# Cross-attention: keys scored and mixed by pairs of tiles, with the maxima of the next batch entry spread over the scores

### What is the reference?

```python
Q = (x_q @ W_Q + b_Q).reshape(B, L, H, dk).transpose(0, 2, 1, 3)
K = (x_k @ W_K + b_K).reshape(B, S, H, dk).transpose(0, 2, 1, 3)
V = (x_v @ W_V + b_V).reshape(B, S, H, dk).transpose(0, 2, 1, 3)
scores = jnp.einsum('bhld,bhsd->bhls', Q, K) / jnp.sqrt(jnp.float32(dk))
attn = jax.nn.softmax(scores, axis=-1)
ctx = jnp.einsum('bhls,bhsd->bhld', attn, V)
```

### What does the change do?

The table now goes by pairs of tiles. For each pair TensorE runs the units ahead of the first tile, its scores, the units ahead of the second tile, its scores, then a list of units, and then mixes both tiles. No tile is scored ahead of its pair any more. Most pairs have two maxima ahead of each tile and two behind the scores. The unit that turns the maxima now comes behind the last values. ScalarE takes both exponentials of a pair and then evacuates the pair's units.

```diff
-BESIDE_TILES = [
-    ([], []),
-    ([], keys_unit(0, 0) + keys_unit(1, 0) + values_unit(2)),
-    (maxima(0, 0, 2), maxima(0, 2, 4)),
-    ([], keys_unit(0, 1) + keys_unit(1, 1) + values_unit(5)),
-    (maxima(0, 4, 6), maxima(0, 6, 8)),
-    (maxima(1, 0, 2), keys_unit(0, 2) + keys_unit(1, 2) + values_unit(8)),
...
-    (maxima(3, 4, 6), maxima(3, 6, 8) + values_unit(9, 10)),
-    ([], [("row",)] + values_unit(11, 12)),
+PAIRS_OF_TILES = [
+    ([0, 1], [[], []],
+     keys_unit(0, 0) + keys_unit(1, 0) + values_unit(0, 1)),
+    ([2, 3], [maxima(0, 0, 2), maxima(0, 2, 4)],
+     maxima(0, 4, 6) + keys_unit(0, 1) + keys_unit(1, 1) + values_unit(2)),
+    ([4, 5], [maxima(0, 6, 8), maxima(1, 0, 2)],
+     maxima(1, 2, 4) + keys_unit(0, 2) + keys_unit(1, 2) + values_unit(3, 4)),
+    ([6, 7], [maxima(1, 4, 6), maxima(1, 6, 8)],
+     maxima(2, 0, 2) + keys_unit(0, 3) + keys_unit(1, 3) + values_unit(5)),
+    ([8, 9], [maxima(2, 2, 4), maxima(2, 4, 6)],
+     maxima(2, 6, 8) + values_unit(6, 7) + values_unit(8)),
+    ([10, 11], [maxima(3, 0, 2), maxima(3, 2, 4)],
+     maxima(3, 4, 6) + values_unit(9, 10)),
+    ([12], [maxima(3, 6, 8)],
+     values_unit(11, 12) + [("row",)]),
 ]
...
             def attend(b, par, ahead):
-                for t in range(NT):
+                for tiles, before, after in BESIDE:
+                    for t, units in zip(tiles, before):
+                        if ahead:
+                            for u in units:
+                                unit(b + 1, 1 - par, u)
+                        score(b, par, t)
                     if ahead:
-                        for u in BESIDE[t][0]:
+                        for u in after:
                             unit(b + 1, 1 - par, u)
-                    if t + 1 < NT:
-                        score(b, par, t + 1)
-                    if ahead:
-                        for u in BESIDE[t][1]:
-                            unit(b + 1, 1 - par, u)
-                    mix(b, par, t)
-                if ahead:
-                    score(b + 1, 1 - par, 0)
+                    for t in tiles:
+                        mix(b, par, t)
```

More of the change, by code:

```diff
@@ L320, in maxima @@
     return [("max", pair, c) for pair in PAIRS[first:last]]
-BESIDE_TILES = [
-    ([], []),
-    ([], keys_unit(0, 0) + keys_unit(1, 0) + values_unit(2)),
-    (maxima(0, 0, 2), maxima(0, 2, 4)),
-    ([], keys_unit(0, 1) + keys_unit(1, 1) + values_unit(5)),
-    (maxima(0, 4, 6), maxima(0, 6, 8)),
-    (maxima(1, 0, 2), keys_unit(0, 2) + keys_unit(1, 2) + values_unit(8)),
[L332 to L336, removed]
-    (maxima(3, 4, 6), maxima(3, 6, 8) + values_unit(9, 10)),
-    ([], [("row",)] + values_unit(11, 12)),
+PAIRS_OF_TILES = [
[13 more added lines that the diff above has]
+     values_unit(11, 12) + [("row",)]),
 ]
-UNITS = [unit for before, after in BESIDE_TILES for unit in before + after]
+UNITS = [unit for tiles, before, after in PAIRS_OF_TILES for unit in sum(before, []) + after]
 NU = len(UNITS)
@@ L346 @@
 BESIDE = []
[L347 to L350, removed]
+upto = 0
+for tiles, before, after in PAIRS_OF_TILES:
+    places = []
+    for units in before + [after]:
+        places.append(list(range(upto, upto + len(units))))
+        upto += len(units)
+    BESIDE.append((tiles, places[:-1], places[-1]))
 K_UNITS = [u for u in range(NU) if UNITS[u][0] == "k"]
@@ L548, in attend @@
             def attend(b, par, ahead):
-                for t in range(NT):
[L550 to L556, removed]
+                for tiles, before, after in BESIDE:
+                    for t in tiles:
+                        n = b * NT + t
+                        slot = (par * NT + t) % 2
+                        rows = TILES[t][1]
+                        act.wait_ge(scores_ready, n + 1)
+                        act.wait_ge(probs_used, n + 1)
+                        nc.scalar.activation(probs[slot][0:rows, :], scores[slot][0:rows, :], ACT.Exp,
+                                             scale=1.0 / HD ** 0.5).then_inc(exp_done, 1)
                     if ahead:
-                        for u in BESIDE[t][0] + BESIDE[t][1]:
+                        for u in after:
                             unit(b + 1, 1 - par, u)
@@ L588, in unit @@
                     else:
-                        wait_evacuated(pe, b - 1, min(u + len(UNITS) - WORK_BANKS, NU - 1))
+                        former = u + len(UNITS) - WORK_BANKS
+                        wait_evacuated(pe, b - 1, former if former < NU else former - WORK_BANKS)
                 if kind == "k":
@@ L680, in _ @@
                 unit(0, 0, u)
-            score(0, 0, 0)
             for b in range(batches):
```

### What does the profiler show before the change?

One profiled execution on the slowest core, in us unless ns is written; L12 is line 12 of the kernel. 1 busy time (PEld: TensorE's weight loads), 2 busy tenths in 40 slices (PEclk: granted clock), 3 DMA queues, 4 the chain that ended last, 5 costly groups with the idle time before them and its releaser, 6 DMA issues. The chain is left out here.

```text
span 2564.5 us, 65064 instructions
## 1 busy us (share of the span) xinstructions
PE 2352.4 (92%) x28672; PEld 1870.3 (73%) x28672; DVE 1561.1 (61%) x2661; ACT 1143.1 (45%) x1605; POOL 875.0 (34%) x637
## 2 busy tenths in 40 slices
PE   4899999999999999999999997867999999399994
PEld 2788888888888888888888885533444446389994
DVE  3455555555655556555555542275988886578885
ACT  2244444444444444444444443453444442155561
POOL 1222122221222212213122112033988884145551
PEclk9899999999999999999999998967555557599997
DMA  2111111111111111111111103004322120456664
GB/s 77 33 37 51 30 51 36 36 52 30 49 38 36 51 30 50 38 36 52 30 49 38 35 15 96 1 5 150 83 62 61 52 53 17 142 194 224 212 215 143
DMA packets 128333, 172.24 MB, mean 67 GB/s; under 512 B 17409, under 2 KB 108545, under 8 KB 127890
## 3 DMA queue, kind: packets, MB, share of 16 engines
q1 hardware_dynamic: 118242, 151.41, 19.6%
q0 software_dynamic: 4416, 12.06, 1.4%
q10 hardware_dynamic: 5392, 4.59, 0.6%
HBM read 128.05 MB, written 23.20 MB: 59 GB/s over the span
## 5 line engine op out<-in xcount | busy, mean ns | idle before, releaser
L453 POOL TENSOR_TENSOR ctx_lo<-ctx_whole,ctx_hi 128x768 fp32r<-128x768 f32 (+1 forms) x128 | 231.4, 1808 | 1120.4 <-DVE ctx_hi L476 1120.4
L493 DVE TENSOR_REDUCE max_part<-work 128x1 f32<-128x384 f32 (+1 forms) x1024 | 531.2, 568 | 80.4 <-PE work L619 62.9
L555 ACT ACTIVATE probs<-scores 128x1024 f32<-128x1024 f32 (+1 forms) x416 | 424.8, 1027 | 123.5 <-PE scores L644 123.5
L488 DVE SCALAR_TENSOR_TENSOR keys_lo<-work,bk,keys_hi 128x384 fp32r<-128x384 f32 (+1 forms) x256 | 162.5, 635 | 446.3 <-ACT keys_hi L535 446.3
L1150 POOL TENSOR_TENSOR xn_T<-delta_rep,xn 128x1024 f32<-128x1024 f32 x128 | 299.4, 2361 | 79.3 <-ACT xn L1167 36.8
L535 ACT ACTIVATE keys_hi<-work,bk 128x384 fp32r<-128x384 f32 (+1 forms) x256 | 152.5, 596 | 376.3 <-PE work L599 376.3
L638 PE MATMUL scores<-q_hi,keys_hi 64*128 64x256 f32 (+1 forms) x1664 | 273.3, 291 | 0.0
L658 PE MATMUL acc<-probs,values 128*17 128x64 f32 x13312 | 266.7, 220 | 7.0 <-ACT probs L555 7.0
L619 PE MATMUL work<-keys_hi,q_hi 64*128 64x384 f32 (+1 forms) x1024 | 256.4, 405 | 13.3 <-POOL q_lo L444 6.7
L638 PE MATMUL scores<-q_lo,keys_hi 64*128 64x256 f32 (+1 forms) x1664 | 262.1, 277 | 0.0
L638 PE MATMUL scores<-q_hi,keys_lo 64*128 64x256 f32 (+1 forms) x1664 | 262.0, 277 | 0.0
(11 more groups left out here) (230 smaller groups left out, 4908.5 us busy)
## 6 DMA issues: line engine op xcount, KB each, us to landing
xs<-in_w_T SPq DMA_DIRECT2D x46, 1024.0 KB
ctx_whole<-in_ctx_T SPq DMA_DIRECT2D x96, 384.0 KB, 3.2
delta_rep<-delta SPq DMA_DIRECT2D x256, 64.0 KB, 2.0
ctx_whole<-in_ctx_T SPq DMA_DIRECT2D x32, 449.0 KB, 3.4
scratch_mixed<-mixed ACTq DMA_DIRECT2D x32, 128.0 KB, 2.0
mixed_b<-scratch_mixed SPq DMA_DIRECT2D x4, 1024.0 KB, 13.4
scratch_z<-z SPq DMA_DIRECT2D x16, 256.0 KB, 2.4
zg<-scratch_z SPq DMA_DIRECT2D x16, 256.0 KB, 3.1
```

Source lines behind the costliest of these rows:

```text
L453: nc.gpsimd.tensor_tensor(ctx_lo[c][:, :, 0:n], s.ctx_whole[c % 2][:, :, 0:n], ctx_hi[c][:, :, 0:n].bitcast(F32), ALU.subtract).then_inc(l ...
L488: nc.vector.scalar_tensor_tensor(keys_lo[par][:, m, start:start + n], bank[:, 0:n], s.bk[:, m:m + 1], keys_hi[par][:, m, start:start + n]. ...
L493: nc.vector.reduce_max(max_part[par][:, place(pair), c:c + 1], bank[:, 0:CHUNKS[c][1]], AX) \
L555: nc.scalar.activation(probs[slot][0:rows, :], scores[slot][0:rows, :], ACT.Exp, scale=1.0 / HD ** 0.5).then_inc(exp_done, 1)
```

### What were the times without the change?

| what | value |
|---|---|
| median of 3 runs | 2565.3 us (2561.39 to 2565.88) |
| the profiled execution's own time | 2566.25 us |
| span of the profile | 2564.5 us |
| TensorE busy over the span | 2352.4 us (92%) |
| TensorE busy from 600 to 1100 us (inside the attention) | 496.22 of 500 us, granted clock 1.00 |
| VectorE, ScalarE busy from 600 to 1100 us | 277.00 us, 237.37 us |
| TensorE's waits for other engines from 600 to 1100 us | 2.0 us for probabilities, 0.3 us for keys |
| exponential of one tile on ScalarE (L555), mean | 1027 ns |

### Faster or slower?

Change in run time: -3.3%.

The kernel after takes 2480.74 us (median of 4 runs, 2471.59 to 2485.04) against 2565.59 us for the kernel before (median of 4, 2561.39 to 2866.02): a ratio of 0.967, interval 0.9647 to 0.9694, 85 us less. The execution of 2866.02 us is a slow run, which the ratio leaves out.

The account below looks back on a forecast made before the run. The prediction took TensorE's own stream to bound the attention: 62 us saved by fewer row changes, less about 9 us of waiting and 3 to 4 us in the last entry, net 50 us faster, 2515 us (2495 to 2545, 8 in 10).

Parts of the forecast that it names:

- main term: In the attention, fewer changes between matmuls of 64 and 128 rows: 2 us for each of 31 entries, 62 us saved.
- the sum: 62 us saved, less about 9 us of waiting and 3 to 4 us in the last entry: net 50 us faster.
- TensorE sets the pace: In the attention, TensorE is busy 496 of 500 us at full clock, so only its own stream can give time.
- Fewer round trips, 2 us per entry, 62 us: Stretches of 128 rows per batch entry fall from 12 to 7, six mixes follow a mix: 6 x 0.25 + 5 x 0.11 us.
- VectorE, meeting six maxima in a stretch of scores, will cost 0.3 us of waiting per entry, 9 us: At 0.57 us per maximum, three banks mostly hide it; about 0.3 us waiting per entry where the last chunk's values follow.
- waits for almost nobody: TensorE in the attention of the kernel before, busy 496 of 500 us, was taken to wait almost never for other engines.
- The last entry, 3 to 4 us more: No units between scores and mixes there, so two exponentials of 1.03 us each stand open in every pair.
- The way to a slower end, 2633 us: Bursts of exponentials and maxima cost TensorE 0.6 us in each of 7 pairs, 31 entries: 130 us; slower at all: 0.09.

### Why was the prediction right in its main term and short in the sum?

The main cause of the gain is the one forecast: fewer changes of TensorE between shapes of matmul, that is between matmuls of 64 rows and of 128 rows and into and out of the mixing. With the waits for maxima and the two waits at the start of an entry taken out of both orders, a batch entry takes 44.77 us tile by tile and 42.80 us by pairs: 1.96 us, over 31 entries 61 of the 84 us by which the attention became shorter. The trace puts about 0.2 of these 1.96 us down to a further wait of the old order, which leaves about 1.75 us, 54 us in all, for the changes. The rest is waiting that the old order had and the new one has not: besides those 0.2 us (7 us in all), 0.36 us per entry for banks that VectorE had yet to read, and 0.45 us for an exponential and for the low part of the keys.

- *TensorE sets the pace.* Right in the main: 499 of 500 us busy after, at the full granted clock (1.00). But "busy" held more waiting than the prediction took it to.
- *Fewer round trips, 2 us per entry, 62 us.* Right in kind and near in size: 1.96 us at most, about 1.75 without the further wait, so that the closeness of 61 us to 62 is in part luck. In the other direction, two maxima put between the mixes of five pairs made an entry 2.08 us longer, 0.42 us per added trip, where a trip takes 0.32 at the places at which nothing else is late. The traces show where the time goes: one mix behind another costs 0.45 us instead of 0.57, and a pair of maxima between two mixes 0.37 instead of 0.17. The price behind a mix is not one of rows: a mix with a 128-row matmul behind it takes 0.57 us as well. The Trainium skill says in "TensorEngine Tiling (Array Packing)", Key Properties, that a change of tiling mode drains TensorE; gaps at just these changes agree with it, 0.3 to 0.35 us for there and back, though no run here tells a drain from another cause of the gap.
- *VectorE, meeting six maxima in a stretch of scores, will cost 0.3 us of waiting per entry, 9 us.* This is the step that failed, and in its sign. The price itself was near: the new order does wait for these banks, 0.38 us per entry (what it gets shorter by when VectorE takes each maximum over 64 columns only). But the old order waited more, 0.74 us by the same test, so the change saved 0.36 us, 11 us in all, where the prediction took off 9. It put the old order's waiting at nothing, as the prediction had it that TensorE "waits for almost nobody". The list of waits (2.3 us in 500) and the busy time (496 of 500) count as waiting only time in which no matmul is open; a matmul that waits beside an open one, in the other half of the array or behind a mix that is still open, shows as busy.
- *Left out of the sum.* The first mix of an entry had only one tile's scores to cover its exponential, and the first maxima came too soon behind the keys. Moving three units one tile earlier in the old order, with no change of rows spared, took the entry from 45.96 to 45.51 us and the kernel from 2566.66 to 2552.61 us. The pairs put those units ahead of the first mix, and so got these 0.45 us, 14 us in all.
- *The last entry, 3 to 4 us more.* Right: 22.83 to 25.95 us.
- *The way to a slower end, 2633 us: exponentials and maxima in bursts keep TensorE waiting in every pair.* It did not come about. No wait for an exponential is listed between 600 and 1100 us of the kernel after, and the table spreads the maxima by twos. With four maxima in a row in five pairs, and all else the same, the kernel took 2611.81 us, 131 us more than with the maxima spread. So the spreading is not a side matter: it makes the pairs pay.

The sum as measured: 54 + 7 + 11 + 14 - 3 = 83 us, against 83.8 us between the two last copies. The prediction had 62 - 9 - 3.5, about 50: its main term was some 8 us too high, and the rest of the sum, where the old order's waits stood at nothing, some 41 us too low.

### What carries over to other kernels?

Count the changes between shapes of matmul (rows of the array in use, and column groups) in the order of an engine that is always busy: here there and back costs 0.3 to 0.35 us, and grouping like with like pays at once, as long as the work that others must do on the results stays spread. Before you call such an engine free of waits, compare the distance from start to start of each step with the shortest distance that the same step shows elsewhere in the trace. An idle column near zero says only that something was open. The waits of the weight loads say more of where: behind maxima they list 16.4 us between 600 and 1100 us of the kernel before, where the matmuls' own list has none. They don't give the price, as they list 17.1 us in the kernel after, which loses less.

### What did the runs show of the hardware that was not expected?

- A cast of VectorE took 0.56 us, or 1.35 us when it began while GpSimd's subtraction was running (832.71 to 834.42 us; the cast from 833.48 to 834.83). In the kernel before this came once in each entry, just ahead of the longest chunk's maxima; in the kernel after the casts lie apart and all 768-column ones from 700 to 900 us take 0.55 or 0.56 us. The Trainium skill states in "SBUF — State Buffer", Who interferes with whom, that VectorE in a two-port mode and GpSimd take a shared port in turn, the later one fully blocked; the cast ending 0.41 us behind GpSimd fits that if the cast ran in such a mode, which no run here shows; held to the very end and then taking its usual 0.56 us, it would have ended 0.15 us later than it did.
- A wait in one half of the array shows late or hardly at all. With short maxima and the units moved in the old order, a maximum began 0.11 us late in one half; the halves stayed that far apart through 14 score matmuls, and the 0.1 us was lost only at the next full-height matmul, 1.6 us later. With four maxima in a row, the fourth began 0.98 us after the first (604.76 to 605.74), where two pairs follow each other in 0.17; 0.84 us was lost per place, with 0.21 us of it shown as idle, because the third was open in the other half until 605.53.
